# A new static order of the items of TensorE, ScalarE, VectorE and GpSimd in a fused attention and feed-forward kernel

## The diff under test

Every list of ORDER gets new numbers, and nothing else is touched: the instructions, their tiles and their semaphores are those of before. Items of one step still run in their old order among themselves, except those of `exp_table` and `gelu_table`, which are all alike. Below are the lists that matter most, first as they were and then as they are.

```diff
 ORDER = {
-    "keep_busy": [1, 2, 3, 4, 5, 7, 9, 11, 15, 18, 20, 39, 41, 61, 82, 93],
-    "x_transpose": [17, 30, 70, 91, 244, 301, 351, 413],
...
-    "k_transpose": [98, 139, 187, 245, 323, 380, 433, 487],
...
-    "p_transpose_even": [134, 179, 216, 306, 377, 436, 474, 520],
-    "p_transpose_odd": [147, 190, 219, 317, 390, 443, 477, 524],
...
-    "norm_transpose": [198, 257, 310, 375, 451, 519, 534, 565],
...
-    "keep_busy_late": [553, 559, 579, 582],
-    "exp_table": [0, 21, 33, 83, 111, 347, 501],
-    "round_weights": [14, 22, 27, 80, 85, 233],
...
-    "p_copy_even": [140, 184, 241, 316, 382, 441, 480, 523],
-    "p_copy_odd": [152, 192, 251, 320, 396, 450, 486, 527],
-    "tanh": [157, 229],
...
-    "norm_copy": [200, 259, 315, 379, 453, 521, 544, 568],
-    "gelu": [220, 222, 230, 269, 279, 281, 327, 338, 339, 392, 394, 403, 478, 490, 494, 532, 539, 542, 554, 560,
-        563, 574, 577, 581],
-    "gelu_table": [232, 261, 277, 278, 399, 488, 489, 533],
-    "silu_tanh": [517, 569, 583, 589],
...
-    "inverse_std": [10, 13, 48, 75, 191, 250, 299, 368, 440, 506, 529, 557],
-    "split_weights": [16, 26, 31, 215, 242, 252],
...
-    "k_inverse": [52, 123, 168, 221, 266, 357, 409, 465],
...
-    "k_norm": [88, 132, 177, 231, 313, 371, 424, 479],
-    "add_b2": [194, 238, 289, 408, 442, 485, 514, 548],
+        "keep_busy": [1, 2, 4, 5, 6, 8, 25, 32, 48, 57, 60, 62, 64, 66, 79, 89],
+        "x_transpose": [12, 19, 68, 99, 238, 289, 352, 410],
...
+        "k_transpose": [92, 135, 175, 234, 320, 366, 431, 481],
...
+        "p_transpose_even": [130, 179, 213, 307, 362, 428, 471, 511],
+        "p_transpose_odd": [142, 187, 239, 311, 378, 437, 477, 517],
...
+        "norm_transpose": [196, 252, 302, 374, 446, 507, 536, 563],
...
+        "keep_busy_late": [534, 583, 584, 586],
+        "exp_table": [371, 340, 495, 444, 3, 590, 152],
+        "round_weights": [15, 20, 28, 176, 191, 197],
...
+        "p_copy_even": [137, 185, 220, 314, 367, 433, 475, 519],
+        "p_copy_odd": [146, 189, 243, 317, 390, 445, 480, 521],
+        "tanh": [194, 548],
...
+        "norm_copy": [199, 254, 308, 377, 450, 509, 541, 566],
+        "gelu": [215, 222, 225, 261, 269, 271, 321, 322, 334, 385, 393, 396, 473, 482, 486, 525, 528, 537, 546, 551,
+        560, 572, 575, 577],
+        "gelu_table": [518, 527, 591, 559, 535, 305, 523, 335],
+        "silu_tanh": [539, 558, 579, 587],
...
+        "inverse_std": [9, 14, 51, 88, 190, 245, 297, 365, 432, 497, 522, 553],
+        "split_weights": [18, 23, 30, 224, 233, 250],
...
+        "k_inverse": [67, 116, 149, 192, 298, 347, 407, 464],
...
+        "k_norm": [83, 125, 169, 219, 309, 358, 421, 474],
+        "add_b2": [200, 247, 315, 404, 500, 502, 524, 545],
 }
```

More of the change, by code:

```diff
@@ L58 @@
-    "dec_context": [95, 173],
-    "k_transpose": [98, 139, 187, 245, 323, 380, 433, 487],
-    "scores_even": [110, 149, 193, 258, 337, 391, 448, 497],
-    "scores_odd": [117, 155, 199, 283, 345, 410, 452, 500],
-    "p_transpose_even": [134, 179, 216, 306, 377, 436, 474, 520],
-    "p_transpose_odd": [147, 190, 219, 317, 390, 443, 477, 524],
-    "apply_values": [164, 208, 267, 324, 400, 456, 491, 530],
-    "output": [175, 228, 280, 352, 420, 467, 505, 541],
-    "shift": [186, 239, 291, 361, 431, 498, 522, 549],
@@ L67 @@
-    "norm_transpose": [198, 257, 310, 375, 451, 519, 534, 565],
-    "up": [204, 206, 226, 265, 272, 276, 319, 332, 335, 383, 388, 398, 461, 482, 484, 526, 528, 538, 551, 555, 561,
-        570, 573, 575],
-    "down": [235, 293, 342, 407, 508, 546, 567, 585],
-    "keep_busy_late": [553, 559, 579, 582],
-    "exp_table": [0, 21, 33, 83, 111, 347, 501],
-    "round_weights": [14, 22, 27, 80, 85, 233],
-    "token_shift": [19, 34, 72, 97, 246, 304, 355, 418],
-    "k_square": [29, 57, 99, 150, 255, 328, 376, 446],
@@ L76 @@
[L76 to L87, removed]
@@ L88 @@
-    "p_copy_even": [140, 184, 241, 316, 382, 441, 480, 523],
-    "p_copy_odd": [152, 192, 251, 320, 396, 450, 486, 527],
-    "tanh": [157, 229],
-    "o_copy": [172, 224, 274, 336, 415, 464, 502, 536],
-    "norm_copy": [200, 259, 315, 379, 453, 521, 544, 568],
-    "gelu": [220, 222, 230, 269, 279, 281, 327, 338, 339, 392, 394, 403, 478, 490, 494, 532, 539, 542, 554, 560,
-        563, 574, 577, 581],
-    "gelu_table": [232, 261, 277, 278, 399, 488, 489, 533],
-    "silu_tanh": [517, 569, 583, 589],
@@ L127 @@
-    "k_sum": [38, 113, 154, 196, 302, 350, 417, 472],
-    "k_inverse": [52, 123, 168, 221, 266, 357, 409, 465],
-    "q_inverse": [60, 96, 146, 203, 275, 334, 387, 447],
-    "q_sum": [69, 106, 138, 183, 284, 326, 393, 455],
-    "q_norm": [79, 119, 161, 212, 292, 343, 402, 460],
-    "k_norm": [88, 132, 177, 231, 313, 371, 424, 479],
-    "add_b2": [194, 238, 289, 408, 442, 485, 514, 548],
+        "keep_busy": [1, 2, 4, 5, 6, 8, 25, 32, 48, 57, 60, 62, 64, 66, 79, 89],
+        "x_transpose": [12, 19, 68, 99, 238, 289, 352, 410],
@@ new lines @@
+        "k_project": [22, 40, 86, 121, 260, 303, 375, 434],
+        "q_project": [29, 44, 94, 127, 249, 300, 370, 424],
+        "dec_tokens": [37, 115],
+        "dec_query": [35, 113],
+        "v_project": [55, 75, 106, 214, 290, 359, 412, 467],
+        "dec_scores": [50, 139],
+        "dec_transpose": [72, 156],
+        "q_transpose": [84, 124, 164, 212, 293, 353, 419, 466],
+        "dec_context": [80, 166],
+        "k_transpose": [92, 135, 175, 234, 320, 366, 431, 481],
+        "scores_even": [101, 145, 188, 242, 333, 383, 442, 487],
@@ new lines @@
+        "scores_odd": [109, 157, 198, 270, 338, 395, 447, 493],
+        "p_transpose_even": [130, 179, 213, 307, 362, 428, 471, 511],
+        "p_transpose_odd": [142, 187, 239, 311, 378, 437, 477, 517],
+        "apply_values": [150, 203, 253, 323, 405, 453, 483, 526],
+        "output": [170, 223, 281, 348, 416, 462, 508, 538],
+        "shift": [184, 236, 288, 356, 422, 491, 514, 544],
+        "norm_transpose": [196, 252, 302, 374, 446, 507, 536, 563],
+        "up": [207, 217, 221, 257, 264, 268, 313, 316, 331, 380, 388, 391, 456, 472, 479, 515, 520, 532, 542, 547,
@@ new lines @@
+        554, 568, 570, 573],
+        "down": [230, 276, 345, 402, 498, 550, 564, 581],
+        "keep_busy_late": [534, 583, 584, 586],
+        "exp_table": [371, 340, 495, 444, 3, 590, 152],
+        "round_weights": [15, 20, 28, 176, 191, 197],
+        "token_shift": [13, 21, 70, 100, 241, 292, 357, 414],
+        "k_square": [26, 45, 91, 141, 266, 325, 386, 440],
+        "dxw_copy": [41, 128],
+        "q_square": [33, 49, 104, 153, 256, 306, 376, 429],
+        "dq_copy": [39, 132],
+        "dec_masks": [34],
@@ new lines @@
+        "v_copy": [59, 81, 117, 246, 295, 364, 427, 490],
+        "win_masks": [78],
+        "dec_exps": [65, 148],
+        "dpT_copy": [76, 160],
+        "q_copy": [87, 129, 167, 227, 312, 361, 423, 478],
+        "k_copy": [96, 140, 183, 237, 328, 372, 436, 485],
+        "exps_even": [111, 154, 201, 278, 342, 403, 452, 496],
+        "exps_odd": [120, 171, 206, 282, 350, 417, 460, 503],
+        "p_copy_even": [137, 185, 220, 314, 367, 433, 475, 519],
+        "p_copy_odd": [146, 189, 243, 317, 390, 445, 480, 521],
@@ new lines @@
+        "tanh": [194, 548],
+        "o_copy": [163, 216, 258, 332, 409, 458, 489, 533],
+        "norm_copy": [199, 254, 308, 377, 450, 509, 541, 566],
[3 more added lines that the diff above has]
+        "silu_tanh": [539, 558, 579, 587],
+        "in_stats": [7, 11, 42, 69],
+        "in_norm": [10, 16, 61, 95],
+        "hT_rest": [17, 24, 82, 105, 244, 296, 363, 418],
@@ new lines @@
+        "tables": [27, 255],
+        "k_rope": [31, 74, 98, 205, 280, 330, 401, 451],
+        "k_sums": [53, 90, 126, 147, 272, 336, 394, 457],
+        "k_clip": [58, 97, 131, 159, 283, 341, 398, 461],
+        "q_sums": [47, 63, 119, 168, 259, 318, 379, 435],
+        "dec_bias": [46, 133],
+        "q_clip": [52, 71, 122, 177, 262, 327, 381, 438],
+        "q_rope": [36, 85, 110, 155, 267, 310, 382, 443],
+        "dec_max": [56, 144],
+        "dec_inverse": [73, 161],
+        "dec_add": [103, 172],
@@ new lines @@
+        "max_even": [108, 151, 195, 251, 339, 389, 448, 492],
+        "max_odd": [114, 165, 204, 277, 346, 406, 455, 499],
+        "inverse_sums_even": [118, 173, 209, 287, 351, 411, 463, 505],
+        "norm_even": [123, 174, 210, 301, 355, 413, 465, 506],
+        "inverse_sums_odd": [136, 178, 229, 294, 368, 425, 469, 510],
+        "norm_odd": [138, 182, 232, 304, 373, 430, 470, 513],
+        "x_add": [180, 231, 284, 354, 420, 468, 512, 543],
+        "ffn_stats": [186, 240, 291, 360, 426, 494, 516, 549],
@@ new lines @@
+        "ffn_norm": [193, 248, 299, 369, 439, 501, 530, 557],
+        "hidden": [218, 226, 228, 263, 274, 275, 324, 326, 343, 387, 397, 399, 476, 484, 488, 529, 531, 540, 552,
+        555, 565, 574, 576, 580],
+        "ffn_add": [235, 286, 349, 408, 504, 556, 571, 585],
+        "half_answer": [561, 562, 578, 588],
```

(10 more changed lines are left out.)

## The computation

```python
# xn: 16 sequences x 256 tokens x 128; two layers of the ffn branch (DEPTH = 2)
xn = layernorm(x)
# branch 1: full attention inside a sequence, one head of 128
q = xn @ w_dec; p = softmax(where(j < i or (i, j) == (0, 0), q @ xn.T, -inf))
s = tanh(concat([xn, p @ xn]) @ w_out.T + b_out)
# branch 2, twice: windowed attention with 8 heads of 64, then a gated MLP
def layer(x):
    q, k, v = split(shift_token(x) @ wqkv)          # 128 -> 3 x 512
    q, k = rotary(l2norm(q) * qs), rotary(l2norm(k) * ks)
    x = x + softmax(masked(8 * q @ k.T)) @ v @ wo   # windows of 64, one window back
    h = layernorm(shift_token(x)) * lg + lb
    a, g = split(h @ w1 + b1)                       # 128 -> 2 x 341
    return x + (a * gelu(g)) @ w2 + b2
out = x + s * silu(layer(layer(xn)))
```

## Where the time went without the edit

| what | value |
|---|---|
| time, median of three executions | 133.22 us (132.93 to 133.47) |
| span of the profiled execution, slowest core (core 2) | 131.6 us |
| spans of the eight cores in it | 129.1 to 131.6 us |
| its mean granted TensorE clock, core 2 | 0.958 |
| busy PE / DVE / ACT / POOL | 113.8 / 101.4 / 98.0 / 82.7 us |
| PE busy from 0 to 25 us | 18.52 us |
| PE busy from 25 to 113 us | 81.74 us of 88 |
| PE busy from 113 to 131.6 us | 13.55 us of 18.6 |

### Its profile

The page is one execution under the profiler, slowest core; times in us unless marked ns, Lnnn a source line. Parts: engine busy times, 40 slices in busy tenths (PEclk is TensorE's granted clock), DMA queues, the critical chain, the costliest instruction groups (busy, mean ns, idle before and its releaser), DMA issues.

```text
span 131.6 us, 3039 instructions; the slowest of 8 cores (129.1 to 131.6 us)
## 1 busy us (share of the span) xinstructions
PE 113.8 (86%) x970; PEld 87.1 (66%) x972; DVE 101.4 (77%) x269; ACT 98.0 (74%) x298; POOL 82.7 (63%) x78
## 2 busy tenths in 40 slices
PE   6648996699999798889969999599999989798890
PEld 2226664567878487758838878487867777697770
DVE  2368789988999767599895967889799954866773
ACT  4254575959999399865986999598996989886440
POOL 0377779996679599948991875569839960410100
PEclk9975799999999999999995999999999999999998
DMA  6699962030000000300000000300000003000001
GB/s 67 216 282 292 313 194 91 4 85 2 0 0 5 0 0 0 87 0 0 0 2 7 0 0 0 80 5 0 0 0 5 2 2 68 17 0 20 5 20 40
DMA packets 3743, 6.29 MB, mean 48 GB/s; under 512 B 542, under 2 KB 1694, under 8 KB 3728
## 3 DMA queue, kind: packets, MB, share of 16 engines
q1 hardware_dynamic: 3728, 6.10, 17.1%
HBM read 4.79 MB, written 0.26 MB: 38 GB/s over the span
## 4 chain that ended last, share of the span: by engine, by line
PE 24%; DVE 14%; issue 9%; POOL 6%; ACT 5%; DVEq 1%; POOLq 1%; ACTq 0%
PE psum L1090 5%; DVE hn L692 4%; PE psum L998 3%; POOL k_rnorm L441 3%; DVE prob L779 3%; PE psum L1008 2%; PE psum L1099 2%; PE psum L1026 2%; PE psum L1038 1%; PE psum L984 1%; ACT L613 1%; POOL rstd L428 1%; PE psum L994 1%; DVE nmax L765 1%; ACT prob L577 1%
## 5 line engine op out<-in xcount | busy, mean ns | idle before, releaser
L577 ACT ACTIVATE prob<-psum,nmax 128x128 f32<-128x128 f32 x64 | 22.6, 368 | 1.4 <-DVE nmax L765 1.2
L428 POOL TENSOR_TENSOR rstd<-var_eps,minus_half 128x1 f32<-128x1 f32 x12 | 7.0, 587 | 17.6 <-DVE var_eps L689 17.6
L441 POOL TENSOR_TENSOR k_rnorm<-k_ssq_c,minus_half 128x8 f32<-128x8 f32 x8 | 13.6, 1698 | 5.0 <-DVE k_ssq_c L727 4.9
L447 POOL TENSOR_TENSOR q_rnorm<-q_ssq_c,minus_half 128x8 f32<-128x8 f32 x8 | 13.1, 1644 | 4.9 <-DVE q_ssq_c L739 4.7
L926 PE MATMUL psum<-wqkv_hi,hT_hi 128*128 128x512 f32 x24 | 12.7, 527 | 4.0 <-POOL wqkv_lo L435 2.3
L1090 PE MATMUL psum<-hnT,w_sb 128*114 128x128 f32 (+1 forms) x96 | 14.2, 286 | 1.0 <-DVE hidT L818 0.9
L779 DVE TENSOR_TENSOR prob<-prob,rden 128x512 f32<-128x512 f32 x16 | 14.3, 896 | 0.4
L765 DVE TENSOR_REDUCE nmax<-psum 128x4 f32<-128x512 f32 x16 | 11.0, 688 | 4.6 <-PE psum L1001 2.5
L1090 PEld LDWEIGHTS psum<-hnT,w_sb 128*114 128x114 f32 (+1 forms) x96 | 12.1, 183 | 2.2 <-issue 1.8
L577 ACT ACTIVATION_READ_ACCUMULATOR prob<-psum,nmax 128x1 f32 x64 | 13.2, 207 | 0.0
L455 POOL TENSOR_TENSOR qab<-qa,qb 128x512 f32<-128x512 f32 x8 | 10.2, 1274 | 3.8 <-DVE qb L749 3.6
(11 more groups left out here) (122 smaller groups left out, 338.9 us busy)
## 6 DMA issues: line engine op xcount, KB each, us to landing
wqkv_sb<-in_wqkv SPq DMA_DIRECT2D x6, 256.0 KB, 10.3
v_mid<-v_sb SPq DMA_DIRECT2D x8, 128.0 KB, 2.7
w_sb<-in_w SPq DMA_DIRECT2D x1, 682.0 KB
wo_sb<-in_wo SPq DMA_DIRECT2D x1, 512.0 KB, 10.0
late_sb<-in_late SPq DMA_DIRECT2D x1, 450.5 KB, 9.4
decode_sb<-in_decode SPq DMA_DIRECT2D x1, 448.0 KB, 7.5
rotate_sb<-in_rotate SPq DMA_DIRECT2D x1, 384.0 KB, 5.5
w_sb<-in_w SPq DMA_DIRECT2D x1, 342.0 KB
```

Of the source, the lines that this page charges most:

```text
L441: pool.tensor_tensor(k_rnorm[:, n % NT, :], k_ssq_c[:, n % 2], minus_half[:], ALU.pow).then_inc(k_rnorm_ready, 1)
L447: pool.tensor_tensor(q_rnorm[:, n % NT, :], q_ssq_c[:, n % 2], minus_half[:], ALU.pow).then_inc(q_rnorm_ready, 1)
L577: ins = act.activation(prob[:, n % 2, e, j * P:(j + 1) * P], S[e][:, j * P:(j + 1) * P], ACT.Exp, bias=nmax[:, n % 2, e, j:j + 1], accum_o ...
```

## A guess before measuring

The prediction took TensorE's matmuls as nearly the bound from 25 to 113 us, leaving only holes and the two ends: 133.2 - 1.7 + 0.3 + 0.3 = 132.1 us, 8 times in 10 between 129.8 and 134.6 us.

## Timing with the edit

Faster: a run takes 4.4% less time than it did.

The kernel after the change takes 127.9 us, against 133.5 us for the kernel before in the same comparison (medians of five executions each): the ratio is 0.956, with a 95% interval of 0.950 to 0.963. In the median of the eight cores the span falls from 129.8 to 125.4 us; on the slowest core it falls from 131.6 to 125.6 us.

What follows compares the result with a forecast made beforehand.

Steps and rivals of the forecast that it cites:

- The failed step: From 25 to 113 us TensorE, busy 81.74 of 88 us, is near its matmul bound; only holes and two ends are winnable.
- The start: Before 25 us: one of the two ends where an order can win, but given no term in the sum.
- a sum that named 1.1 us in all: Whole kernel: 1.7 us won in TensorE's waits for hn, 0.3 us and 0.3 us lost near the end, giving 132.1 us.
- The holes: TensorE's waits for hn at norm_transpose, 3.2 us in all, the longest 1.4 us; about 1.7 us counted as won.
- The path that the prediction gave for one of them: Before 58 us, GpSimd's 2.08 us inverse of k and 0.57 us rstd, one behind the other, hold up norm_transpose.
- the longest hole: TensorE near 84 us, tile pass 3: 1.4 us, filled by the even transpose of the probabilities and the transpose of k.
- The end: Kernel's tail: GELU load moved, 0.3 us lost; two new loads behind the last silu_tanh, about 0.3 us lost again.
- two new table loads: Behind the last silu_tanh: exponential and GELU, twice 1.28 us, ending near 131.8 against 131.6 us; about 0.3 us lost.
- The GELU load: Ahead of the last copies of the probabilities: gelu 0.3 us sooner, values 0.8 us later, counted as 0.3 us lost.
- The rival: ScalarE and VectorE, busy 98.0 and 101.4 us, open similar new holes elsewhere; nothing won, 134.6 us; slower given 0.29.

## Afterwards

### Why the change wins 4.4%, and where the prediction was wrong

**The main cause.** The gain of 5.6 us comes from the order of the first 70 us, and the larger part of it from the stretch between 30 and 70 us. With the new order in that stretch alone the kernel was 2.3% faster (ratio 0.977, 0.971 to 0.983), with it in the first 30 us alone 1.35% faster (0.987, 0.981 to 0.992), with both 4.5% (0.955, 0.947 to 0.963), and with it behind 70 us alone 0.3% (0.997, 0.993 to 1.001). The parts add up to the whole change of 4.4% within their intervals. The last part is the least certain: in the traces of the median core the lead of the new order grows from 3.8 us at the residual add behind the attention of the fourth tile pass to 4.9 us at the last residual add, and the end of the kernel takes 0.5 us of it back.

**The failed step.** The prediction read from TensorE's 81.74 busy us of 88 (25 to 113 us) that the kernel is close to the bound of its matmuls there, and counted as winnable only the 3.2 us in which norm_transpose, the transpose of the normalised MLP input hn, holds up TensorE: 1.7 us of them. The start it put at nothing without a reason, although TensorE was busy for only 18.5 of the first 25 us. What the runs showed in place of these terms is about 1.8 us for the start and about 3.1 us for the stretch from 30 to 70 us, where the waits for hn were only 1.5 us (core 0). So a sum that named 1.1 us in all met 5.6 us. It also had no term for TensorE's clock. Of the 6.0 us by which the span of the slowest core shrank, 3.2 us are idle time of TensorE (from 17.8 to 14.6 us) and 2.8 us are busy time (from 113.8 to 111.0 us), though its matmuls are the same; the profile models the ends of matmuls, so that this split is rough.

**What the stretch from 30 to 70 us wins.** This is where the first tile passes of the second layer start while those of the first finish. The new order changes it on several engines at once: TensorE runs the down projection of pass 1 ahead of the output of pass 2 and puts the q projection of pass 5 ahead of norm_transpose, VectorE adds the MLP's result of pass 1 ahead of the statistics of pass 2, and GpSimd inverts the norms of k of passes 2 and 3 earlier. With the new order in this stretch alone, TensorE's waits for hn between 30 and 79 us fall from 1.5 to 0.2 us on core 0, and a wait of 0.4 us ahead of an x_transpose is gone, while others of 0.5 us appear. From the first to the fourth residual add behind the attention it is 35.5 instead of 37.7 us there. The listed waits account for only a part of these 2.2 us, and which of the moved items win the rest was not tried.

A smaller part is a fall of TensorE's clock that the slowest core of the kernel before has and the new order mostly avoids. That core in windows, and the same product of 512 columns ahead of the fall and in it:

```profile
66.00:69.40 3.40, 1.96 (x13) 1.22 (x12) 3.13 (x9) 2.92 (x11) 3.31 (x3) 1.00 0.01 2
69.40:72.80 3.40, 3.40 (x13) 2.91 (x14) 1.94 (x4) 2.31 (x5) 0.06 (x1) 0.50 0.03 7
```

```profile
65.62 0.39 PE L927 MATMUL psum<-wqkv_lo,hT_hi 128*128 128x512 f32 x1
...
69.75 0.63 PE L927 MATMUL psum<-wqkv_lo,hT_hi 128*128 128x512 f32 x1
```

TensorE was busy for 1.96 us of the first stretch, at a granted 2.4 GHz, and was granted 1.2 GHz in the second, where the product took 0.63 instead of 0.39 us. From the third to the fourth residual add behind the attention it was 17.2 us on this core and 15.8 us on a core without the fall, so one fall cost 1.4 us. The Trainium skill, in "TensorE: Matmul & The Clock Gate", section "What's actually happening", says that the clock is set by how busy TensorE has been of late; these rows agree. They do not settle when it falls: on core 0 of the same execution TensorE was busy for 1.97 of 3.40 us (65.4 to 68.8 us), and its clock stayed at 2.4 GHz. With the new order in this stretch and no work behind 70 us changed, TensorE on one core was busy in the same windows for 2.88 us and then 3.40 us, and no core fell there:

```profile
66.00:69.40 3.40, 2.88 (x18) 2.14 (x17) 3.24 (x10) 3.35 (x8) 3.00 (x3) 1.00 0.03 7
69.40:72.80 3.40, 3.40 (x51) 2.86 (x49) 3.37 (x6) 3.27 (x9) 3.24 (x4) 1.00 0.01 2
```

How the 3.1 us divide can be estimated from the spans and mean granted clocks of the cores, over 12 executions of the kernel before and 5 with the new order in this stretch alone on the same chip. Before, 47 of 96 cores had a mean clock under 0.965; they took 132.1 us on average, the others 130.7 us, and the slowest core was always one of the 47. With the new order in the stretch it was 3 of 40 cores, with 130.0 us, and the others took 128.4 us. By this estimate about 2.3 us are won at a like clock, by work that moved up, and the rest by falls that became rare. It is no more than an estimate: where in the span the low clock lay is on record for the profiled executions only, and the mean can leave out the start of a core (last section). Filling one hole there with dummy matmuls, so that no core fell near 70 us, won 0.4% with an interval that reaches to nothing (0.996, 0.991 to 1.001).

**The start was missed.** With the new order in the first 30 us alone 1.35% were won. Two things differ there, the order of the work and the moment at which TensorE is granted 2.4 GHz for good: 13.5 to 16.5 us before, 10.9 to 13.4 us after. The traces tell them apart in part. In the kernel with the new start alone two cores had the full clock from 14.2 and 14.7 us, and began the second residual add behind the attention at 52.16 and 52.30 us; two cores of the kernel before with the full clock from 14.5 and 14.8 us began it at 53.47 and 53.58 us. That is 1.3 us by the order at a like clock. A third core with the new start had the full clock from 12.4 us and began the add at 51.07 us, so that an earlier clock seems to give about 1 us more. Leaving out five of the dummy matmuls at the start changed nothing (ratio 1.003, 0.996 to 1.009), but it brought the full clock no sooner either. Which of the moved items make the better start was not tried.

**The holes were named rightly, and one of them was priced wrongly.** The 3.2 us in which norm_transpose holds up TensorE do shrink to 0.7 us in the new order. The path that the prediction gave for one of them, GpSimd's inverse of k ahead of rstd, is as it said, though three other items of GpSimd, 2.7 us in all, stand between the two: in the new order rstd has to wait 2.30 us for VectorE. But the longest hole, 1.4 us near 84 us, is worth nothing by itself: with three of TensorE's items moved so that it is filled, the kernel was no faster (ratio 1.003, 0.999 to 1.008), and the 1.40 us came back as waits of 0.39, 0.46 and 0.55 us for VectorE, GpSimd and ScalarE. The kernel that kept this hole and had the new order up to 70 us won 4.5%; the one with the new order behind 70 us alone has no wait for hn above 0.8 us (core 0) and won 0.3%. To price this hole at its length made the forecast gain too large; that the whole forecast was still too small comes from the terms that it lacked.

**The end was read rightly in kind.** The prediction had two new table loads, which no later work needs, stand behind the last tanh and run past the end that the kernel had before. In the trace they end at 125.37 us, 2.2 us behind the last sum, and the tail behind that sum grew by about 0.5 us (2.5 instead of 1.9 us), where 0.3 us was said. The page "ScalarE: Activation LUTs" of the Trainium skill, section "What ACT_TABLE_LOAD costs", gives about 1283 ns for a load, and about 2.66 us for a whole switch with a drain of the engine. The traces have 1283 ns for the load and no such drain: ahead of the load at 108.94 us and behind it the neighbouring activations of ScalarE stand within 0.03 us, so that the switch costs about 1.3 us here. The GELU load moved ahead of the copies of the probabilities as foreseen: from the end of the last exponential to the first gelu it is 2.9 us instead of 3.6 us, and to the first product with the values 3.0 instead of 2.5 us; 0.7 us sooner and 0.5 us later, where 0.3 and 0.8 us had been said. What those parts of the tail are worth in time was not measured.

**The rival did not come.** The prediction's way to the other side was that ScalarE and VectorE open new holes of 1.4 us and more, and that nothing is won. One such hole is new: 1.8 us ahead of the second transpose of the input, at 7.6 us, for VectorE. Another of 1.4 us, ahead of the first transpose, is not new (0.8 us before on the slowest core, 1.9 us on core 0), and the other new waits are small (0.5 us ahead of a q transpose, 0.5 us at a shift). All waits of TensorE that the profile lists for the slowest core add up to 13.9 us before and 10.9 us after.

### What to carry to other kernels

A hole in the queue of the busiest engine need not be worth its length: the one that was filled here came back in three pieces. Look at what releases it, and price the chain behind that, before counting it. Nor do the holes that can be named bound what an order can win: look at the start and at the clock of the busiest engine too. When a whole order changes, splice the two orders at points where both have done the same items; each splice keeps every dependence and gives the share of one stretch, and a one-off item such as a table load has to be kept with the stretch that needs it. Compare the orders by when the same item runs, since the busy time of the engine hardly moves (36.3 against 36.7 us in 40 us), and a count of matmuls depends on which items fall into the window.

### What the hardware showed that I had not expected

The mean granted clock of a core can be read too high. For the slowest core of the kernel after, the profile gives a mean of 1.000, yet in its first 13 us a matmul of 512 columns takes 0.63 us, as long as in the kernel before at a granted 1.2 GHz (0.63 us at 69.75 us of its slowest core), and later 0.40 us (timeline of TensorE):

```profile
11.37 0.63 PE L929 MATMUL psum<-wqkv_hi,hT_lo 128*128 128x512 f32 x1
...
14.54 0.40 PE L929 MATMUL psum<-wqkv_hi,hT_lo 128*128 128x512 f32 x1
```

The record of the clock on that core begins only at 13.3 us, with its first rise. So the mean of 1.00 against 0.96 before is no measure of what the change won; the durations of equal matmuls are. The kernel before was granted 2.4 GHz early, from 4.6 to 8.0 us on its slowest core, while TensorE was busy for 1.07 us of that stretch, and was back at 1.2 GHz from 8.0 to 14.8 us.
